# Cross-attention of a Perceiver stack: GpSimd divides the exponentials before they are turned, one batch further ahead

**Profile.** How to read it: one execution, slowest core, us unless ns; L and a number is a source line. 1 busy time by engine, 2 the same in 40 slices (tenths; PEclk the granted TensorE clock), 3 DMA queues, 4 the chain that set the end, 5 groups by cost and what they waited for, 6 DMA issues and landing times. The chain is left out here.

```text
span 3835.0 us, 108088 instructions
## 1 busy us (share of the span) xinstructions
PE 3522.4 (92%) x40262; PEld 2847.3 (74%) x40262; DVE 2170.0 (57%) x7197; ACT 1500.1 (39%) x4462; POOL 942.5 (25%) x1510
## 2 busy tenths in 40 slices
PE   7997888899989669999997999989999999998899
PEld 6886777777778558888786777778666578886776
DVE  2444722555554488888782665657533466666755
ACT  2222432455544223333332555556211155554522
POOL 0000211233221133333341323334311011111241
PEclk9887999999999789999999999999899999999899
DMA  5333333412200200000004111100611321110233
GB/s 178 113 110 117 144 120 113 96 55 56 59 20 0 99 18 2 2 3 2 2 2 91 50 47 40 44 7 1 217 46 45 102 62 38 38 39 7 64 102 115
DMA packets 168712, 236.39 MB, mean 62 GB/s; under 512 B 14249, under 2 KB 144297, under 8 KB 166633
## 3 DMA queue, kind: packets, MB, share of 16 engines
q1 hardware_dynamic: 161632, 214.11, 18.5%
q0 software_dynamic: 6816, 18.69, 1.3%
HBM read 211.78 MB, written 38.94 MB: 65 GB/s over the span
## 5 line engine op out<-in xcount | busy, mean ns | idle before, releaser
L3098 POOL TENSOR_TENSOR l1fu_second_weighed<-l1fu_second,l1fu_parts 128x256 bf16<-128x256 bf16 x384 | 254.7, 691 | 425.5 <-DVE l1fu_second L3342 425.5
L3161 PE MATMUL l1fu_ps_y<-l1fu_key_out,l1fu_weighed 128*128 128x256 f32 x1024 | 271.0, 411 | 2.8 <-DVE l1fu_weighed L3351 2.4
L3150 PEld LDWEIGHTS l1fu_ps_u<-l1f_xnT_all,l1fu_key_in 128*128 128x128 f32 x2048 | 246.3, 192 | 11.8 <-issue 6.7
L3150 PE MATMUL l1fu_ps_u<-l1f_xnT_all,l1fu_key_in 128*128 (+1 forms) x2048 | 246.7, 275 | 0.0
L3161 PEld LDWEIGHTS l1fu_ps_y<-l1fu_key_out,l1fu_weighed 128*128 128x128 f32 x1024 | 195.0, 200 | 35.6 <-DVE l1fu_weighed L3351 6.2
L3223 ACT ACTIVATE l1fu_act_out<-l1fu_ps_u 128x512 f32<-128x512 f32 x128 | 76.4, 597 | 285.1 <-PE l1fu_ps_u L3150 285.1
L3351 DVE TENSOR_TENSOR l1fu_weighed<-l1fu_act_out,l1fu_plane 128x512 f32<-128x512 f32 x128 | 92.0, 719 | 120.7 <-ACT l1fu_act_out L3223 89.0
L3337 DVE TENSOR_TENSOR l1fu_first<-l1fu_index,l1fu_counted 128x1024 bf16<-128x1024 bf16 x128 | 157.5, 1231 | 2.2
L3140 PE MATMUL l1fu_ps_p<-l1fu_second_weighed,l1fu_first 64*128 64x32 bf16 x6144 | 115.7, 192 | 40.2 <-POOL l1fu_second_weighed L3098 37.7
L3140 PEld LDWEIGHTS l1fu_ps_p<-l1fu_second_weighed,l1fu_first 64*128 64x128 bf16 x6144 | 101.2, 96 | 60.3 <-issue 48.6
L980 ACT ACTIVATE l3x_scores<-l3x_scores,l3x_minus_big 128x257 f32<-128x257 f32 x256 | 129.0, 511 | 3.8 <-DVE l3x_minus_big L1068 3.8
(11 more groups left out here) (681 smaller groups left out, 8708.4 us busy)
## 6 DMA issues: line engine op xcount, KB each, us to landing
rows_by_expert<-in_zeros_dram SPq DMA_DIRECT2D x1, 17544.0 KB
l0x_ctxT<-in_ctx_T_dram SPq DMA_DIRECT2D x32, 514.0 KB, 4.2
l0x_ctx_rows<-in_ctx_dram SPq DMA_DIRECT2D x64, 256.0 KB
l0f_w<-in_L_ffn_w_dram SPq DMA_DIRECT2D x16, 1024.0 KB, 4.8
l1x_ctx_sb<-in_ctx_T_dram SPq DMA_DIRECT2D x64, 256.0 KB, 2.8
l2x_ctx_sb<-in_ctx_T_dram SPq DMA_DIRECT2D x64, 256.0 KB, 2.8
l3x_ctx_sb<-in_ctx_T_dram SPq DMA_DIRECT2D x64, 256.0 KB, 2.8
l1x_mask_raw<-in_mask_int_dram SPq DMA_DIRECT2D x16, 514.0 KB, 3.9
```

What stands on the lines that cost most here:

```text
L3098: last = nc.gpsimd.tensor_tensor(second_weighed[:, k % 2, part], second[:, k % 2], parts[:, 1 - par, part, TC * k:TC * k + TC].unsqueeze(2 ...
L3150: last = nc.tensor.matmul(ps_u[:, k % 2, j, :], key_in[:, c, JS * k + j, :], xnT_all[:, c, bass.ts(tile, P)], start=(c == 0), stop=(c == C ...
L3161: last = nc.tensor.matmul(ps_y, weighed[:, k % 2, j, :], key_out[:, JS * k + j, :], start=(k + j == 0), stop=(k == K - 1 and j == JS - 1))
```

**Old kernel.**

| what | value |
|---|---|
| the profiled execution's own time | 3836.9 us |
| its span | 3835.0 us |
| busy, share of the span | TensorE 92%, VectorE 57%, ScalarE 39%, GpSimd 25% |
| layer 2's cross-attention, first to last turn | about 2100 to 2540 us of the span |
| in 2100 to 2540 us | TensorE busy 424.87 of 440 us, granted clock 0.99 |
| GpSimd in 2200 to 2400 us, mean of one: two steps of the layer norm's root | 230 and 567 ns |
| GpSimd in 2200 to 2400 us, mean of one: put tail keys | 197 ns |
| GpSimd, 128x256 f32 product or sum in other layers | 612 to 789 ns |

**Computes.**

```python
q = (x @ Wq.T + bq).reshape(B, N, H, D)
k = (context @ Wk.T + bk).reshape(B, M, H, D)
v = (context @ Wv.T + bv).reshape(B, M, H, D)
scores = jnp.einsum('bnhd,bmhd->bhnm', q, k) * SCALE
bias = jnp.where(ctx_key_padding_mask[:, None, None, :] != 0, 0.0, neg).astype(scores.dtype)
attn = jax.nn.softmax(scores + bias, axis=-1)
out = jnp.einsum('bhnm,bmhd->bnhd', attn, v).reshape(B, N, C)
return out @ Wo.T + bo
```

**Patch.** GpSimd multiplies all of a batch's exponentials (4 x 257 a row) in place by the inverse row sums before TensorE turns them. `share`, its turning, its copy and the weighing go; VectorE picks the halves out of the output with a constant column. Keys, scores, maxima and exponentials each run one batch further ahead, the turned layer-norm tile and the queries come one turn earlier, and GpSimd's mask bias and tail keys are split in two parts (batches 0 to 2, batch 3), the first at t = 0. In GpSimd's turn 0 the order is now root, tail keys, mask bias, x plus bias, division. The core of the diff:

```diff
@@ gpsimd
-            def shares(i, at, before2):
+            def norm_probs(i, at, before2):
                 b, n = at
+                pool.wait_ge(per_batch["inv_ready"][b], n)
+                nc.gpsimd.tensor_tensor(scores[:, b], scores[:, b], rinv[:, b].unsqueeze(2).broadcast_to([P, R, KEYS]),
+                                        ALU.mult).then_inc(per_batch["probs_normed"][b], 1)
                 if before2:
                     pool.wait_ge(per_batch["o_ready"][before2[0]], before2[1])
-                pool.wait_ge(per_batch["exp_ready"][b], n)
+                pool.wait_ge(per_batch["probs_normed"][b], n)
                 nc.gpsimd.tensor_tensor(tail_share[:, b % 2], ...
-                pool.wait_ge(per_batch["inv_ready"][b], n)
-                nc.gpsimd.tensor_tensor(share[:, b % 2], rinv[:, b].unsqueeze(2).broadcast_to([P, R, 32]),
-                                        core.table("same_half").unsqueeze(1).broadcast_to([P, R, 32]),
-                                        ALU.mult).then_inc(per_batch["share_ready"][b], 1)
...
                     if t == 0:
+                        if not last:
+                            layer_norm_root(pool, nc, s, n + 1, mean[:], rstd[:], core.table("minus_half"))
+                            put_tail_keys(i + 1, n + 1, slice(0, BT - 1))
+                            mask_bias(n + 1, slice(0, BT - 1))
                         if "bo" in rows:
                             after(pool, s["x_done"], n - 1)
                             nc.gpsimd.tensor_tensor(x_plus_bo[:], core.x[:, i, :], rows["bo"][:], ALU.add).then_inc(
                                 s["x_biased"], 1)
-                        if not last:
-                            layer_norm_root(pool, nc, s, n + 1, mean[:], rstd[:], core.table("minus_half"))
                     if not last and t == 1:
-                        put_tail_keys(i + 1, n + 1)
-                        mask_bias(n + 1)
+                        put_tail_keys(i + 1, n + 1, slice(BT - 1, BT))
+                        mask_bias(n + 1, slice(BT - 1, BT))
                     if ahead:
...
-                        shares(i + (t + 1) // BT, ahead, before)
+                        norm_probs(i + (t + 1) // BT, ahead, before)
@@ tensor
             def turn_probs_1(at, before):
...
-                pe.wait_ge(per_batch["exp_ready"][b], n)
+                pe.wait_ge(per_batch["probs_normed"][b], n)
...
-                    now, before, ahead, ahead2, ahead3 = (batch(t + k, n, first, last) for k in (0, -1, 1, 2, 3))
+                    now, before, ahead2, ahead3, ahead4 = (batch(t + k, n, first, last) for k in (0, -1, 2, 3, 4))
                     turn_probs_1(now, before)
-                    if ahead3:
-                        keys(ahead3, ahead2)
+                    if not last and t == 1:
+                        queries(n + 1)
+                    if ahead4:
+                        keys(ahead4, ahead2)
                     if not first and t == 0:
                         tile_output(n - 1, n)
-                    if not last and t == 1:
+                    turn_probs_2(now)
+                    if ahead3:
+                        score(ahead3, ahead2)
+                        values(ahead3, ahead4)
+                    outputs(now, before)
+                    if not last and t == 0:
                         turn_xn(n + 1)
-                    turn_probs_2(now)
-                    turn_shares(now, before)
-                    if ahead2:
-                        score(ahead2, ahead)
-                    if ahead3:
-                        values(ahead3)
-                    outputs(now)
-                    if not last and t == 1:
-                        queries(n + 1)
@@ scalar
-                    if ahead:
-                        exps(ahead, range(0, 1))
-                    if ahead3:
-                        keep_keys(ahead3)
...
-                    keep_shares(now, before2)
-                    if ahead:
-                        exps(ahead, range(1, R))
+                    if ahead2:
+                        exps(ahead2, range(0, 1))
+                    if ahead4:
+                        keep_keys(ahead4)
+                    if ahead2:
+                        exps(ahead2, range(1, R))
@@ vector
-            def weigh(at, before):
+            def own_halves(at):
...
-                nc.vector.tensor_tensor(weighed[:].rearrange("p c h q -> p (c h q)"), ps_out, shareT[:, b % 2],
-                                        ALU.mult).then_inc(per_batch["o_weighed"][b], 1)
+                nc.vector.tensor_scalar(other_half[:], ps_halves[:, :, 1, :], own_half[:, 1:2], None, ALU.mult).then_inc(
+                    per_batch["other_half"][b], 1)
...
-                nc.vector.tensor_tensor(oT[:, :, b, :], weighed[:, :, 0, :], weighed[:, :, 1, :], ALU.add).then_inc(
-                    per_batch["oT_kept"][b], 1)
+                nc.vector.scalar_tensor_tensor(oT[:, :, b, :], ps_halves[:, :, 0, :], own_half[:, 0:1], other_half[:],
+                                               ALU.mult, ALU.add).then_inc(per_batch["oT_kept"][b], 1)
...
-                    if ahead2:
-                        maxima(ahead2)
                     if ahead3:
+                        maxima(ahead3)
                         keep_values(ahead3)
-                    if ahead:
-                        inverse(ahead)
-                    weigh(now, before)
-                    if not last and t == 0:
-                        tile_normed(i + 1, n + 1)
+                    if ahead2:
+                        inverse(ahead2)
+                    own_halves(now)
```

More of the change, by code:

```diff
@@ L68, in constant_tables @@
         "half_of_feature": 0.25 * ((p[:, None] % 32) // HD == np.arange(2)[None]),
-        "same_half": (p[:, None] % 64) // 32 == np.arange(32)[None] // HD,
+        "own_half": (p[:, None] % 32) // HD == np.arange(2)[None],
     }
@@ L636, in cross_attention @@
                      """ctx_loaded k_ready kT_ready v_ready v_kept scores_ready biased_ready max_ready
-                     exp_ready inv_ready share_ready tail_share_ready probs_turned_1 probs_turned_2 probsT_1 probsT_2
-                     shares_turned shares_kept o_ready o_weighed oT_kept""".split()}
+                     exp_ready inv_ready probs_normed tail_share_ready probs_turned_1 probs_turned_2 probsT_1 probsT_2
+                     o_ready other_half oT_kept""".split()}
         pack = core.pack(tag)
@@ L657, in cross_attention @@
         big = sb("big", [P, BT, R])
-        share, tail_share = sb("share", [P, 2, R, 32]), sb("tail_share", [P, 2, R, 32])
-        shareT = sb("shareT", [P, 2, P])
+        tail_share = sb("tail_share", [P, 2, R, 32])
         probsT = sb("probsT", [P, 2, 2, R, P])
-        weighed = sb("weighed", [P, C, HH, S])
+        other_half = sb("other_half", [P, C, S])
         oT = sb("oT", [P, C, BT, S])
@@ L667, in cross_attention @@
         ps_o, ps_x = ps("ps_o", [P, 512]), ps("ps_x", [P, 512])
-        ps_out, ps_share, ps_kt = ps_o[:, 0:P], ps_o[:, P:2 * P], ps_o[:, 256:256 + C * B]
+        ps_out, ps_kt = ps_o[:, 0:P], ps_o[:, 256:256 + C * B]
+        ps_halves = ps_out.rearrange("p (c h q) -> p c h q", c=C, h=HH)
+        own_half = core.table("own_half")
         ps_q, ps_y = ps_x[:, 0:D], ps_x[:, D:2 * D]
@@ L702, in _ @@
                 if mask:
-                    wait(sp, s["mask_bias_ready"], i)
+                    wait(sp, s["mask_bias_ready"], i * 2)
                     load_mask(i)
@@ L726, in _, with put_tail_keys, mask_bias @@
         def _(pool):
[L727 to L733, removed]
+            def put_tail_keys(i, n, batches):
+                after(pool, per_batch["scores_ready"][batches.stop - 1], n - 1)
+                nc.gpsimd.tensor_copy(kT[:, batches, :, K2].rearrange("p b c -> p c b"),
+                                      k_tail[:, :, bass.ds(i * BT + batches.start, batches.stop - batches.start)]).then_inc(
+                    s["tail_put"], 1)
+            def mask_bias(n, batches):
                 if mask:
-                    after(pool, per_batch["biased_ready"][BT - 1], n - 1)
+                    after(pool, per_batch["biased_ready"][batches.stop - 1], n - 1)
                     wait(pool, s["mask_loaded"], n * 16)
-                    nc.gpsimd.tensor_scalar(bias[:], mask_raw[:], 0.0, MASKED, ALU.is_equal, ALU.mult).then_inc(
-                        s["mask_bias_ready"], 1)
-            def shares(i, at, before2):
+                    nc.gpsimd.tensor_scalar(bias[:, batches], mask_raw[:, batches], 0.0, MASKED, ALU.is_equal,
+                                            ALU.mult).then_inc(s["mask_bias_ready"], 1)
+            def norm_probs(i, at, before2):
                 b, n = at
+                pool.wait_ge(per_batch["inv_ready"][b], n)
+                nc.gpsimd.tensor_tensor(scores[:, b], scores[:, b], rinv[:, b].unsqueeze(2).broadcast_to([P, R, KEYS]),
```

(84 more changed lines are left out.)

**Outcome.** Change in run time: +1.1%.

The changed kernel takes 3880.3 us (median of 8 runs, 3866.81 to 3886.24) against 3838.27 us (10 runs), a ratio of 1.0107 with a 95% interval of 1.0093 to 1.012: slower by about 42 us, or 1.1%. The profiled execution took 3885.54 us.

What follows compares the result with a forecast made beforehand. The prediction took TensorE to bound the cross-attentions; two masked layers +20 us, layer 3 -18 and edges +10 made +12 us, 3849 us. The range was 3805 to 3895 us.

Steps and rivals of the forecast that it cites:

- TensorE bounds these stages and counts alone: Cross-attentions: TensorE busy 196 of 200 us at full clock, so only what it does or waits for counts.
- turn 0 of the masked layers gets a wait for the division: Layers 1 and 2, turn 0: TensorE waits some 1.9 us once a tile for GpSimd's division, 28 us a masked layer.
- a line through two small products: GpSimd's division over 128x1028: 2.7 us, from 408 ns for 128 and 735 ns for 256 elements.
- nothing waits in turn 1: Turns 1 to 3: GpSimd has about 4.5 us of work in 6.6, division a turn ahead, so no wait.
- the turning of the shares: TensorE work removed from every turn: 0.29 us a turn, 1.15 us a tile, 18 us for each of three layers.
- the edges: First batch's turning and last turns of each layer: 3 to 4 us longer a layer, 10 us in all.
- +20 for the two masked layers' inner tiles: Layers 1 and 2: 28 us of waiting against 18 saved in each, +20 us together.
- -18 for layer 3's: Layer 3, with neither mask nor output bias: division ends in time, so it keeps its 18 us gain.
- The case named for a faster kernel: Division takes 1.8 us, wait shrinks to 1 us, masked layers gain 3 us each: 3815 us; faster had chance 0.34.

**Why the prediction was right in its direction and too low in its size.**

A turn is one batch's pass through the five engines, four to a tile; turning, below, is TensorE's transpose.

The main cause: in the two masked layers GpSimd can't finish its serial work between the layer norm's statistics and the end of batch 1's division (root, tail keys, 2.85 us of mask bias, x plus bias, 1.90 us of division: 6.7 us) before TensorE wants that batch, once a tile. Moving only the mask bias behind the division took the kernel from 3880.3 to 3831.49 us and each masked tile from 28.7 and 28.5 to 26.8 us; shortening only the division took it to 3830.88 us.

- That TensorE bounds these stages and counts alone: right. It was busy 196 of 200 us before, and with the bias moved it is busy 199.4 of 200. (A turn of layer 2 took 6.91 us before and not the 6.85 named; nothing in the sum hangs on it.)
- That turn 0 of the masked layers gets a wait for the division, from a chain that begins with the statistics and holds the mask bias, and that turns 2 and 3 and layer 3 get none: right, and shown by the two runs, with the bias moved and with the division shortened. Its size was put at 1.9 us; turn 0 holds 1.1 to 1.2 us of it. The mis-sized part was the division, estimated at 2.7 us by a line through two small products and measured at 1.90 us.
- That nothing waits in turn 1: wrong. Turn 1 lost 0.6 to 0.7 us to VectorE's spreading of the queries, held up by the division running beside it. With GpSimd made to wait for the spreading, turn 1 fell from 8.0 to 6.99 us and the kernel to 3854.76 us. The two waits together come to 1.7 and 1.9 us, near the 1.9 foreseen for the first alone, by chance.
- That the turning of the shares is worth 0.29 us a turn, 1.15 us a tile, 18 us a layer: wrong, and this is the step of the sum that failed most. Layer 3, where no wait is added, gained 0.19 us a tile, 2.6 us. The 0.31 us read from the timeline held 0.17 us of "issue" that stand before the scores after the change too (the timeline of the changed kernel has 0.17 us of it again in each turn), so the turning of the shares held TensorE for 0.14 us: turn 3 went from 6.33 to 6.23, layer 3's turn 2 from 6.26 to 6.10. And the layer norm's turned tile, now turned right before the queries that need it, brought a wait of its own, 0.26 us a tile; layer 3, 3160 to 3480 us (us in all, times, longest):

```profile
PEld l3x_ps_x L801 <- ACT l3x_xnT L935: 3.1, 12, 0.3
```

  With the spreading kept apart in the masked layers that wait was hidden behind turn 0's, and turn 1 took 6.99 instead of 7.33 us.
- What the prediction didn't see on the gain's side: in the masked layers before, turn 2 took 6.90 us against 6.26 in layer 3, as TensorE waited for shares that GpSimd made behind the mask bias; before, 2200 to 2400 us (us in all, times, longest):

```profile
PE l2x_ps_o L871 <- POOL l2x_share L751: 3.4, 8, 0.4
```

  The change takes turn 2 to 6.10 us in all layers. So a masked tile without the new waits takes 26.80 us against 27.64 before, a gain of 0.84 us, still short of 1.15.
- That the edges cost 10 us: they cost 17.0. The division was named for the start and the last turns for the end. Shortening the division left the start as it was: the start holds the keys, the scores and the exponentials of one more batch ahead of the first turn, 5.5 to 6.0 us a layer. The last three turns became shorter, 15.08 to 12.54 us, as their keys and scores had been made. Tile 0 of layer 2 grew by 3.7 us, and most of that is the main cause again: TensorE stood 2.00 us for the division, and with the mask bias moved behind it the tile took 28.3 us, where the kernel before had 28.0.

```profile
2148.09 0.63 PE L860 MATMUL l2x_ps_p<-const,l2x_scores 128*128 128x128 f32 x4 [2.00 <-POOL l2x_scores L746]
```

  Tile 0 of layer 3 grew by 3.9 us: the keys of the fifth batch are now wanted in turn 0, and its context had not landed. The kernel before had such a wait too, 1.25 us in turn 1. In layer 3 now (timeline):

```profile
3125.86 3.06 PEld L823 LDWEIGHTS l3x_ps_kv<-l3x_ctx_sb,weights 128*128 128x128 f32 x8 [2.19 <-DMA l3x_ctx_sb<-in_ctx_T_dram]
```

  These eight weight loads also took 3.06 us where eight take 1.60 in an inner tile: the windows of layer 3's start after (first two rows) and before the change show a granted clock of 0.63, thus partly the lower of its two levels, in turn 0 of tile 0, where it was full before, and TensorE had been busy 6.41 of 13 us ahead of it.

```profile
3110.00:3123.00 13.00, 6.41 (x65) 3.73 (x65) 4.55 (x20) 5.16 (x15) 2.31 (x2) 0.95 1.20 178
3123.00:3135.00 12.00, 10.21 (x83) 7.47 (x80) 6.10 (x27) 4.87 (x20) 3.83 (x7) 0.63 0.26 66
```

```profile
3060.00:3073.00 13.00, 7.51 (x58) 5.03 (x59) 3.30 (x13) 4.46 (x13) 0.16 (x1) 1.00 1.24 178
3073.00:3087.00 14.00, 12.98 (x155) 10.29 (x154) 9.15 (x39) 7.12 (x25) 3.00 (x9) 1.00 0.66 128
```

  Of the 3.9 us the later context is 0.9, by the two waits; how much of the rest is the clock was not separated; over the five kernels with the changed schedule that tile of layer 3 takes 29.1 to 31.2 us.

In sum, predicted +20 for the two masked layers' inner tiles, -18 for layer 3's and +10 for the edges; measured +27.8, -2.6 and +17.0. The case named for a faster kernel, a division of 1.8 us and 3815 us in all, took the right duration and still went wrong, for the second wait and the small gain were missing from it. That the forecast had the right direction is thus in part luck: with the division at its measured 1.90 us, its own sum would have come out below the kernel before.

On the lock between the two engines, the Trainium skill, page "SBUF — State Buffer", section "Who interferes with whom", says that a VectorE instruction with two SBUF inputs contends with a GpSimd instruction that reads SBUF, and that the later one waits for the whole of the earlier. The trace agrees: the spreading reads two SBUF operands, began 0.5 us behind the start of a division, and its two instructions, 0.76 us together when alone, ended 0.6 us behind the end of that division. By it, the spreading in turn 1 could have been checked against the division ahead of the prediction.

**What to carry to other kernels.**

Before handing an idle engine a new piece of work, follow its program in order through the one turn in which it also has its once-a-tile jobs: a busy share of 33% before and 53% after said nothing of the 6.7 us chain that TensorE had to wait for. Put the piece that another engine needs next first, and what is wanted only later (here the next tile's mask bias) behind it; here that order alone turned 1.1% slower into 0.3% faster. A step's worth is not its distance to the next start in the timeline: the gap in front of the next instruction may stay when the step goes.

**What was not expected of the hardware.**

A VectorE instruction of 170 ns on 128x4 elements in SBUF took 620 ns beside a division, and ended with it (3122.46 and 3122.44 us), while the pass over 128x257 out of PSUM just ahead of it kept its 0.42 us. Layer 3, first tiles (timeline):

```profile
3120.54 1.90 POOL L746 TENSOR_TENSOR l3x_scores<-l3x_scores,l3x_rinv 128x1028 f32<-128x1028 f32 x1 [27.21 <-DVE l3x_rinv L1084]
...
3121.38 0.42 DVE L1052 CUSTOM_DVE_ANT_0 l3x_scores<-l3x_ps_s,weights 128x257 f32<-128x257 f32 x1
...
3121.84 0.62 DVE L1057 TENSOR_SCALAR l3x_minus_big<-l3x_big 128x4 f32<-128x4 f32 x1
```

GpSimd's product over 128x1028 f32 took 1.90 us each time, 1.66 ns for an element beyond the first 128 (408 ns); its comparison and multiplication for the mask bias took 3.7 us for 1028 elements, twice that, though it reads one tensor instead of two. The Trainium skill, page "GPSIMD Engine Reference", section "Elementwise — side-by-side cycle accounting", gives 4497 ns for a sum over 2048 f32 elements; an estimate from that, 2.2 ns an element, would be 2.3 us for 1028, and the trace shows 1.90.
